# Six raw weight buffers instead of four for the expert blocks, with the attention's raw weights loaded in the middle of the blocks

## The chip, the cores and the metric

The kernel runs on 8 cores of one Trainium2 chip, four cores to a die. A core has five engines (TensorE, VectorE, ScalarE, GpSimd as POOL, and SyncE as SP, which here only issues transfers) and 16 DMA engines that serve all its queues. The metric is the device time in microseconds of the slowest core.

## What is computed

Two layers over x (4, 512, 512) with a context of (4, 512, 128). The second step, a mixture of experts, is what the change is about:

```
x = x + tanh(g_xattn[0]) * graph(ctx, layernorm(x))           # top-k search over similarities
h = layernorm(x)
routed = sum over the 2 chosen of 8 experts: w * ((silu(h Wg) * (h Wu)) Wd)     # hidden 256
shared = (silu(h Sg) * (h Su)) Sd                              # hidden 512
x = x + tanh(g_ffn[0]) * (routed + shared)
x = x + tanh(g_xattn[1]) * softmax(layernorm(similarities of x and ctx))
x = x + tanh(g_ffn[1]) * (x + gated mlp, modulated by a causal attention with Wq, Wk, Wv, Wo)
```

## The kernel before

Each pair of cores shares one of the four batch elements, and each core computes all of its 512 tokens (four tiles of 128 partitions) up to the attention. The phases run one after the other in every engine's program: graph, moe, kv, attention, mlp. Every engine executes its own list in order and meets the others at semaphores.

Expert weights come in units. A unit is one expert, or half of the shared expert: gate, up and down weights laid out as one tile of 128 x 3072 float32, 1536 KB, loaded by one transfer. Units 0 and 1 are the shared halves, 2 to 9 the eight experts (blocks 0 to 7), 10 to 16 the extra blocks (8 to 14), whose expert is known only after routing, so that POOL gathers them with an indirect DMA (`load_extra`, L890). A unit lands in a raw buffer (`unit_raw`). ScalarE copies it to a rounded tile (`unit_hi`, L266 for gate and up, L270 for down), and VectorE or POOL subtract to get the rest (`unit_lo`, L275). Only then may the raw buffer be written again: `raw_free` waits for the three subtractions of the last unit that used the buffer. There are two hi/lo pairs, so splitting runs two units ahead of use.

There are six raw buffers. Numbers 0 and 1 have memory of their own. Number 2 lies over `at_w`, whose place the graph phase uses as scratch. Numbers 3 and 4 lie over the first three quarters of `at_raw`, where the attention's raw matrices go. Number 5 lies over the transposed tokens `xT_hi`, which the shared units read. Before, the blocks rotate over 0, 5, 1 and 2, and only the later MLP uses 3 and 4.

A block takes 128 rows of `rows_by_expert` in DRAM. GpSimd scatters the normalised tokens there (`place`, L880). SP loads block b's rows with `stage` into one of four `bl_kept` tiles (L899) and stores the block's result with `store` (L904). TensorE transposes the rows (`turn_rows`, L923), then runs gate/up (L952), turns the hidden values and runs down (L999). VectorE's `hidden_lo` (L986) runs once per block and serves below as the block's clock. TensorE's loop for block b is: gate/up of b+1, turn of hidden b, `turn_rows` of b+2, down of b. ScalarE's loop splits gate/up of unit b+5 after `rows_hi` of b+2. The result tile is one of two, so block b+2's output waits for block b's store.

SP's list is what the change rewrites. In the graph phase it loads the inputs, units 0 and 1, issues the clearing of `rows_by_expert` (3840 KB, L871), and then loads the four attention matrices of 1024 KB each and three small vectors (`att.load`, L1311 to L1315). In the moe phase it waits for the end of the graph, loads units 2, 3 and 5, stages four blocks, waits for the shared gate/up products, loads unit 4, and enters a loop over the blocks in which it loads unit b+6, stages block b+4 and stores block b. `slot_done` waits until the last unit of a buffer has been split. After the blocks, the first attention matrices are scaled by ScalarE in the last turns (L1327), and the rest is wanted in the kv phase.

Of the kernel before, what the change touches and what calls it, by code (L numbers as in the profile page):

```python
# [49 lines left out]
E_ = 8  # L50
# [6 lines left out]
SHARED = 2  # L57
# [5 lines left out]
F_ = 2048  # L63
MLP_UNITS = F_ // UH
RAWS = 6
BLOCK_RAWS = (0, 5, 1, 2)
MLP_RAWS = (0, 1, 3, 4)
STAGED = 4

# [60 lines left out]
def build_program(nc, i, out):  # L130


    with ExitStack() as ctx:
        place = {}

        def sb(name, shape, dt=F32):
            place[name] = -(-nc.sbuf_base // 32) * 32
            return ctx.enter_context(nc.sbuf_tensor(name, shape, dt))

        def over(name, shape, dt, under, words=0):  # L140

            return nc.alloc_sbuf_tensor_at(name, shape, dt, offset=place[under] + 4 * words)

        def sem(name):
            return ctx.enter_context(nc.semaphore(name))

        bank = ctx.enter_context(nc.psum_tensor("bank", [P, 8, 512], F32))
        g = dict(
            over=over, i=i, out=out, bank=bank, x=sb("x", [P, T, D]), ident=sb("ident", [P, P]),
            gates=sb("gates", [P, 8]), tg=sb("tg", [P, 4]), stats=sb("stats", [P, T, 6]), mv=sb("mv", [P, T, 2]),  # L150
            rstd=sb("rstd", [P, T]), nmr=sb("nmr", [P, T]), var=sb("var_eps", [P, T]), nmean=sb("minus_mean", [P, T]),
            minus_half=sb("minus_half", [P, T]),
            n_sc=sb("n_scale", [P, T]), n_bi=sb("n_bias", [P, T]), mod=sb("mod", [P, SLOTS, RK]),
            r_sc=sb("r_scale", [P, T]), r_bi=sb("r_bias", [P, T]),
            ctxT=sb("ctxT", [C, N]), gamma=sb("kv_gamma", [P, N]), beta=sb("kv_beta", [P, N]),
            kvT=sb("kvT", [C, N]), kv=sb("kv", [P, T, C]), kv_bk=sb("kv_bk", [C, 1]),
            rw=sb("router_w", [P, DC, E_]),

            raw=[sb(f"unit_raw{p}", [P, UW]) for p in range(2)],
            w_hi=[sb(f"unit_hi{p}", [P, UW], F32R) for p in range(2)],  # L160
            w_lo=[sb(f"unit_lo{p}", [P, UW], F32R) for p in range(2)],
            xT_hi=sb("xT_hi", [P, DC * N], F32R), xT_lo=sb("xT_lo", [P, DC * N], F32R),
            sil=sb("silu", [P, 2, 512]), hid=sb("hidden", [P, 2, 512]),
            h_hi=sb("h_hi", [P, 2, 1024], F32R), h_lo=sb("h_lo", [P, 2, 1024], F32R),
            vector_chain=Count(sem("vector_chain")), pool_chain=Count(sem("pool_chain")),
            raw_in=[sem(f"unit_raw{p}_arrived") for p in range(RAWS)],
            extra_in={p: sem(f"unit_raw{p}_gathered") for p in BLOCK_RAWS},
            gate_h=sem("unit_gate_hi_ready"), gate_l=sem("unit_gate_lo_ready"),
            up_h=sem("unit_up_hi_ready"), up_l=sem("unit_up_lo_ready"),
            d_h=sem("unit_down_hi_ready"), d_l=sem("unit_down_lo_ready"),  # L170
            kv_in=sem("kv_weights_arrived"),
        )
        att = AttentionWeights(sb, sem)
        g["ml"] = mlp_operands(sb, sem, g)

        g["raw"] += [over("unit_raw2", [P, UW], F32, "at_w")]
        g["raw"] += [over(f"unit_raw{p}", [P, UW], F32, "at_raw", (p - 3) * UW) for p in (3, 4)]
        g["raw"] += [over("unit_raw5", [P, UW], F32, "xT_hi")]
        g["rows"] = nc.dram_tensor("rows_by_expert", (BLOCKS * P, D), F32).ap()
        g["found"] = nc.dram_tensor("outputs_by_expert", (BLOCKS * P, D), F32).ap()  # L180
        phases = [phase(sb, sem, g, att) for phase in (phase_graph, phase_moe, phase_kv, phase_attention, phase_mlp)]
        with nc.Block() as block:
            @block.sync
            def _(sp):
                for phase in phases:
                    phase["sync"](sp)

            @block.gpsimd
            def _(pool):
                for phase in phases:  # L190
                    phase["gpsimd"](pool)

            @block.tensor
            def _(pe):
                for phase in phases:
                    phase["tensor"](pe)

            @block.scalar
            def _(act):
                for phase in phases:  # L200
                    phase["scalar"](act)

            @block.vector
            def _(dve):
                for phase in phases:
                    phase["vector"](dve)
# [14 lines left out]
def raw_of(u):  # L221

    if u >= MLP_FIRST:
        return MLP_RAWS[(u - MLP_FIRST) % len(MLP_RAWS)]
    return u if u < 3 else BLOCK_RAWS[(u - 3) % len(BLOCK_RAWS)]


def raw_arrived(g, u):

    loads = sum(raw_of(w) == raw_of(u) and is_extra(w) == is_extra(u) for w in range(u + 1))  # L230
    return (g["extra_in"] if is_extra(u) else g["raw_in"])[raw_of(u)], 16 * loads


def raw_free(eng, g, u):

    last = max((w for w in range(u) if raw_of(w) == raw_of(u)), default=-1)
    for done in (g["gate_l"], g["up_l"], g["d_l"]):
        at_least(eng, done, last + 1)


def slot_done(eng, g, p):

    last = max(w for w in range(MLP_FIRST) if raw_of(w) == p)
    for done in (g["gate_l"], g["up_l"], g["d_l"]):
        eng.wait_ge(done, last + 1)


def unit_load(sp, g, u):

    raw_free(sp, g, u)  # L250
    if u < MLP_FIRST:
        src = g["i"]["moe_w"][E_ + u if u < SHARED else u - SHARED]
    else:
        src = g["i"]["mlp_w"][u - MLP_FIRST]
    sp.dma_start(g["raw"][raw_of(u)][:], src).then_inc(raw_arrived(g, u)[0], 16)
# [75 lines left out]
def phase_graph(sb, sem, g, att):  # L331
    i, x, bank, ident, gates, tg = g["i"], g["x"], g["bank"], g["ident"], g["gates"], g["tg"]
# [60 lines left out]
    def sync(sp):  # L393
        sp.dma_start(wq[:], i["gr_Wq"]).then_inc(w_in, 16)
        sp.dma_start(wk[:], i["gr_Wk"]).then_inc(w_in, 16)
        sp.dma_start(ctxT[:], i["ctxT"]).then_inc(c_in, 16)
        for t in range(T):
            sp.dma_start(x[:, t, :], i["x"][t]).then_inc(x_in, 16)
        for k, (src, n) in enumerate(((i["g_xattn"], 2), (i["g_ffn"], 2), (i["gr_gamma"], 1))):
            sp.dma_start(gates[:, 2 * k:2 * k + n], src.partition_broadcast(P)).then_inc(g_in, 16)  # L400
        sp.dma_start(kv_wk[:], i["kv_WkT"]).then_inc(g_in, 16)
        sp.dma_start(g["kv_bk"][:], i["kv_bk"].unsqueeze(1)).then_inc(g_in, 16)
        unit_load(sp, g, 0)
        sp.dma_start(g["gamma"][:], i["kv_gamma"].partition_broadcast(P)).then_inc(g["kv_in"], 16)
        sp.dma_start(g["beta"][:], i["kv_beta"].partition_broadcast(P)).then_inc(g["kv_in"], 16)
        sp.dma_start(g["rw"][:], i["router_w"].rearrange("(c p) e -> p c e", p=P)).then_inc(g["kv_in"], 16)
        unit_load(sp, g, 1)
        g["blocks"].clear(sp)
        att.load(sp, i)

    def tensor(pe):

# [607 lines left out]
def phase_moe(s_, sem, g, att):  # L1020
# [21 lines left out]
    units = Units(sem, "moe", g, range(SHARED), range(T), (xT_hi, xT_lo), lambda u, t: tg[:, 2:3])  # L1042
# [12 lines left out]
    def sync(sp):  # L1055

        sp.wait_ge(g["graph_x"], T)
        unit_load(sp, g, 2)
        unit_load(sp, g, 3)
        unit_load(sp, g, 5)  # L1060
        for b in range(STAGED):
            blocks.stage(sp, b)

        units.u_ps.wait(sp, 2 * units.groups)
        unit_load(sp, g, 4)
        for b in range(BLOCKS):
            u = b + 6
            if u < SHARED + E_:
                unit_load(sp, g, u)
            if b + STAGED < BLOCKS:  # L1070
                blocks.stage(sp, b + STAGED)
            blocks.store(sp, b)
# [216 lines left out]
class AttentionWeights:  # L1289
# [19 lines left out]
    def load(self, sp, i):  # L1309
        for k, (name, s) in enumerate((("WqT", self.q_in), ("WkT", self.q_in), ("Wo", self.v_in), ("Wv", self.v_in))):  # L1310
            sp.dma_start(self.raw[:, k, :].rearrange("p (c o) -> p c o", c=DC),  # L1311
                         i[name].rearrange("(c p) o -> p c o", p=P)).then_inc(s, 16)
        sp.dma_start(self.A[:], i["A"].rearrange("(c p) r -> p c r", p=P)).then_inc(self.small_in, 16)
        sp.dma_start(self.ln1[:], i["ln1_w"]).then_inc(self.small_in, 16)
        sp.dma_start(self.ln2[:], i["ln2_w"]).then_inc(self.small_in, 16)  # L1315
# [1001 lines left out]
```

## Time and profile before

| | us |
|---|---|
| median of 3 runs | 431.04 |
| lowest and highest | 429.05, 440.68 |
| profiled execution, its own time | 432.75 |
| span of its slowest core (core 1) | 430.9 |
| spans of the eight cores | 423.7 to 430.9 |
| busy on core 1: PE, DVE, ACT, POOL | 316.0, 294.0, 239.0, 137.5 |

The profile is one execution on core 1. The page shows each engine's busy share in 40 slices of 10.8 us. The chain of waits follows the work back from the last instruction. Timelines give the start of an instruction in microseconds from the start of the span, how long it took, its line, and in brackets how long its engine sat idle before it and what ended that. DMA share is the mean busy share of the 16 DMA engines. A landing time runs from the issue of a transfer until its data is in place.

### The profile page before, as it was taken

The page shows a single profiled execution, that of the slowest core. Times are in us where ns is not written, and L with a number is a line of the kernel's source. Part 1 is how long each engine was busy: PE and PEld are TensorE (multiplying, and loading weights), DVE is VectorE, ACT ScalarE, POOL GpSimd, SP SyncE. Part 2 cuts the span into 40 slices and gives each one's busy share as a digit, 9 for nine tenths or more (in the row PEclk, how much of TensorE's full clock was granted, in tenths as well). Part 3 has the DMA queues.
Part 4 walks back from the last instruction along what each step waited for, and adds up shares of the span by engine and source line. Part 5 has one row for each costly group of instructions (what it writes and reads, how often), then busy time and mean ns, then how long its engine had stood idle before and what let it go on. Part 6 is the DMA issues. An engine that isn't in the chain of part 4 may idle for free.

```text
span 430.9 us, 5297 instructions; the slowest of 8 cores (423.7 to 430.9 us)
## 1 busy us (share of the span) xinstructions
PE 316.0 (73%) x1686; PEld 267.1 (62%) x1686; DVE 294.0 (68%) x662; ACT 239.0 (55%) x414; POOL 137.5 (32%) x299
## 2 busy tenths in 40 slices
PE   4500006799898996996840698897798789999996
PEld 1200005378677774775620577697798789999995
DVE  0799998757577886767544779443668865756653
ACT  2789992547427875857736446831067465435520
POOL 4377760427000030110007453553057221422400
PEclk9955556589889999998985595699669698889999
DMA  5899800445793999998115540179820056551001
GB/s 138 272 326 243 264 1 0 148 147 140 255 293 129 300 337 316 342 332 289 51 48 152 152 184 2 31 214 211 188 53 3 0 189 250 166 210 67 2 0 49
DMA packets 18651, 69.93 MB, mean 162 GB/s; under 512 B 3914, under 2 KB 4362, under 8 KB 14730
## 3 DMA queue, kind: packets, MB, share of 16 engines
q1 hardware_dynamic: 15984, 52.07, 39.6%
q0 software_dynamic: 2640, 17.53, 12.7%
q8 instruction: 13, 0.21, 0.2%
q14 instruction: 14, 0.11, 0.1%
HBM read 54.35 MB, written 10.49 MB: 150 GB/s over the span
## 4 chain that ended last, share of the span: by engine, by line
PE 47%; DVE 21%; DMA 11%; ACT 5%; issue 5%; SPq 5%; POOL 4%; ACTq 0%; POOLq 0%; DVEq 0%
PE bank L628 12%; DVE gr_junk L549 8%; PE bank L658 7%; DMA unit_raw<-in_moe_w,ro_weights_at 6%; PE bank L952 5%; SPq L1703 4%; PE bank L999 4%; PE bank L1832 3%; PE bank L1926 3%; PE bank L1911 2%; POOL rows_by_expert L880 2%; POOL bl_back L913 2%; DMA rows_by_expert<-bl_kept,ro_at 1%; PE bank L420 1%; PE bank L434 1%
## 5 line engine op out<-in xcount | busy, mean ns | idle before, releaser
L275 DVE TENSOR_TENSOR unit_lo<-unit_raw,unit_hi 128x1024 fp32r<-128x1024 f32 x65 | 81.2, 1283 | 14.8 <-ACT unit_hi L266 9.6
L266 ACT ACTIVATE unit_hi<-unit_raw 128x1024 fp32r<-128x1024 f32 x50 | 50.1, 1052 | 14.1 <-DMA unit_raw<-in_moe_w,ro_weights_at 11.0
L275 POOL TENSOR_TENSOR unit_lo<-unit_raw,unit_hi 128x1024 fp32r<-128x1024 f32 x10 | 25.0, 2500 | 61.4 <-ACT unit_hi L266 61.3
L434 PE MATMUL bank<-ident,gr_sim 128*128 128x128 f32 x32 | 6.6, 400 | 47.4 <-DVE gr_sim L571 47.4
L628 PE MATMUL bank<-ml_xT_hi,unit_hi 128*128 128x256 f32 x128 | 37.5, 293 | 0.0
L628 PE MATMUL bank<-ml_xT_hi,unit_lo 128*128 128x256 f32 x128 | 37.4, 292 | 0.0
L628 PE MATMUL bank<-ml_xT_lo,unit_hi 128*128 128x256 f32 x128 | 37.4, 292 | 0.0
L462 ACT ACTIVATE gr_junk<-gr_sim,gr_mid 128x512 bf16<-128x512 f32 x48 | 34.7, 723 | 3.9 <-POOL gr_mid L504 1.4
L434 PEld LDWEIGHTS bank<-ident,gr_sim 128*128 128x128 f32 x32 | 6.4, 311 | 47.6 <-issue 47.6
L890 POOL DMA_INDIRECT unit_raw<-in_moe_w,ro_weights_at x7 | 8.9, 1269 | 75.3 <-DVE unit_lo L275 75.3
L270 ACT ACTIVATE unit_hi<-unit_raw 128x1024 fp32r<-128x1024 f32 x25 | 26.4, 1054 | 10.4 <-PE bank L658 10.4
L999 PE MATMUL bank<-unit_hi,bl_hT_hi 128*128 128x512 f32 x30 | 14.2, 472 | 18.0 <-DVE bl_hT_lo L986 18.0
L672 ACT ACTIVATE h_hi<-hidden 128x512 fp32r<-128x512 f32 x12 | 7.6, 632 | 35.2 <-DVE hidden L710 35.2
L628 PEld LDWEIGHTS bank<-ml_xT_lo,unit_hi 128*128 128x128 f32 x128 | 25.7, 201 | 0.2
L628 PEld LDWEIGHTS bank<-ml_xT_hi,unit_hi 128*128 128x128 f32 x128 | 25.6, 200 | 0.2
L628 PEld LDWEIGHTS bank<-ml_xT_hi,unit_lo 128*128 128x128 f32 x128 | 25.7, 201 | 0.0
L952 PE MATMUL bank<-unit_hi,bl_xT_hi 128*128 128x512 f32 x60 | 24.3, 406 | 0.0
L952 PE MATMUL bank<-unit_hi,bl_xT_lo 128*128 128x512 f32 x60 | 24.0, 400 | 0.0
L952 PE MATMUL bank<-unit_lo,bl_xT_hi 128*128 128x512 f32 x60 | 24.0, 399 | 0.0
L2082 DVE TENSOR_REDUCE at_max<-bank 128x1 f32<-128x256 f32 (+1 forms) x32 | 16.6, 550 | 9.3 <-PE bank L1887 9.1
L2017 ACT ACTIVATE at_probsT<-bank 128x768 f32<-128x768 f32 x16 | 13.0, 811 | 16.0 <-PE bank L1915 16.0
L731 DVE SCALAR_TENSOR_TENSOR x<-bank,tg,x 128x512 f32<-128x512 f32 x24 | 17.4, 746 | 5.2 <-PE bank L658 5.1
(334 smaller groups left out, 987.0 us busy)
## 6 DMA issues: line engine op xcount, KB each, us to landing
unit_raw<-in_moe_w SPq DMA_DIRECT2D x10, 1536.0 KB, 9.5
unit_raw<-in_mlp_w SPq DMA_DIRECT2D x8, 1536.0 KB, 7.8
rows_by_expert<-bl_kept SPq DMA_DIRECT2D x1, 3840.0 KB, 28.5
bl_kept<-rows_by_expert SPq DMA_DIRECT2D x15, 256.0 KB, 8.9
outputs_by_expert<-bl_out SPq DMA_DIRECT2D x15, 256.0 KB, 4.5
at_K<-h_hi SPq DMA_DIRECT2D x8, 256.0 KB, 4.5
unit_hi<-in_values POOLq DMA_DIRECT2D x1, 1056.0 KB, 6.4
unit_lo<-in_values POOLq DMA_DIRECT2D x1, 1056.0 KB, 9.2
```

What stands on the lines that cost most here:

```text
L266: act.activation(g["w_hi"][buffer_of(u)][:, part], raw[:, part], ACT.Copy).then_inc(ready, 1)
L270: act.activation(g["w_hi"][buffer_of(u)][:, DOWN], raw_ready(act, g, u)[:, DOWN], ACT.Copy).then_inc(g["d_h"], 1)
L275: return eng.tensor_tensor(g["w_lo"][buffer_of(u)][:, part], g["raw"][raw_of(u)][:, part], g["w_hi"][buffer_of(u)][:, part].bitcast(F32), ...
L434: last = pe.matmul(bank[:, t, q * P:(q + 1) * P], S[:, q, t * P:(t + 1) * P], ident[:], start=True, stop=True)
L462: act.activation(junk[:, t, :], S[:, t, :], ACT.Sign, bias=mid[:, t:t + 1], scale=-1.0, accum_out=cnt[:, t:t + 1]).then_inc(cnt_s, 1)
L549: last = dve.tensor_scalar(junk[:, t, :], S[:, t, :], now[:, t:t + 1], None, ALU.is_ge, ALU.add, accum_out=cnt[:, t:t + 1])
L628: last = pe.matmul(to, w[:, at:at + P], a[:, d, :], start=m == 0 and (k == 0 or not more), stop=m == len(passes) - 1 and not more)
L658: last = pe.matmul(g["bank"][:, 4 + at % 4, :], a[:, h, c * n + j * P:c * n + (j + 1) * P], w[:, GU + c * D:GU + (c + 1) * D], start=m == ...
L731: self.acc_r.mark(dve.scalar_tensor_tensor(x[:, t, :], g["bank"][:, 4 + (J * u + j) % 4, :], self.scale(u, t), x[:, t, :], ALU.mult, ALU.add))
L952: last = pe.matmul(to, a[:, d, :], both, start=m == 0, stop=m == len(passes) - 1)
L999: last = pe.matmul(g["bank"][:, 6 + b % 2, :], a[:, c, :], w[:, GU + c * D:GU + (c + 1) * D], start=m == 0, stop=m == len(passes) - 1)
L1703: sp.dma_start(full[k * HD:(k + 1) * HD, own, :].bitcast(F32), part[hp].bitcast(F32)).then_inc(placed[j], 16)
```

## The change

The blocks rotate over all six raw buffers, in an order written out by hand, so that the units of blocks 0 and 1 can land in buffers 3 and 4 during the graph phase. Extra blocks still use 0, 1, 2 and 5. Since buffers 3 and 4 lie where the attention's matrices go, these four loads leave the graph phase. SP issues them in turn 8 of its loop over blocks, after it has waited for the last unit in buffer 4, ahead of that turn's stage and store. The three small vectors stay in the graph phase. In the moe phase, units 4 and 6 are loaded after the graph, unit 5 as soon as the shared gate/up products are done, then the first four stages, then unit 7; the loop loads unit b+8.

```diff
-BLOCK_RAWS = (0, 5, 1, 2)
+BLOCK_RAWS = (0, 1, 3, 4, 2, 5, 0, 1, 3, 4, 2, 5, 0, 1, 2, 5, 0)
+EXTRA_RAWS = (0, 1, 2, 5)
...
-            extra_in={p: sem(f"unit_raw{p}_gathered") for p in BLOCK_RAWS},
+            extra_in={p: sem(f"unit_raw{p}_gathered") for p in EXTRA_RAWS},
...
-    return u if u < 3 else BLOCK_RAWS[(u - 3) % len(BLOCK_RAWS)]
+    return BLOCK_RAWS[u]
...
         g["blocks"].clear(sp)
-        att.load(sp, i)
+        unit_load(sp, g, 2)
+        unit_load(sp, g, 3)
+        att.load_small(sp, i)
...
         sp.wait_ge(g["graph_x"], T)
-        unit_load(sp, g, 2)
-        unit_load(sp, g, 3)
+        unit_load(sp, g, 4)
+        unit_load(sp, g, 6)
+
+        units.u_ps.wait(sp, 2 * units.groups)
         unit_load(sp, g, 5)
         for b in range(STAGED):
             blocks.stage(sp, b)
-
-        units.u_ps.wait(sp, 2 * units.groups)
-        unit_load(sp, g, 4)
+        unit_load(sp, g, 7)
         for b in range(BLOCKS):
-            u = b + 6
+            u = b + 8
             if u < SHARED + E_:
                 unit_load(sp, g, u)
+            if b == SHARED + E_ - 2:
+
+                slot_done(sp, g, 4)
+                att.load(sp, g["i"])
             if b + STAGED < BLOCKS:
                 blocks.stage(sp, b + STAGED)
             blocks.store(sp, b)
...
+    def load_small(self, sp, i):
         sp.dma_start(self.A[:], i["A"].rearrange("(c p) r -> p c r", p=P)).then_inc(self.small_in, 16)
         sp.dma_start(self.ln1[:], i["ln1_w"]).then_inc(self.small_in, 16)
         sp.dma_start(self.ln2[:], i["ln2_w"]).then_inc(self.small_in, 16)
```

## Rows read from the trace of the kernel before

**Rows 1.** The page: span, DMA engines in 40 slices, chain by engine
```profile
span 430.9 us, 5297 instructions; the slowest of 8 cores (423.7 to 430.9 us)
...
DMA  5899800445793999998115540179820056551001
...
PE 47%; DVE 21%; DMA 11%; ACT 5%; issue 5%; SPq 5%; POOL 4%; ACTq 0%; POOLq 0%; DVEq 0%
```

**Rows 2.** Chain that ended last, in order: start us, us, what
```profile
107.73 6.37 DMA rows_by_expert<-bl_kept,ro_at
114.49 4.86 DMA bl_kept<-rows_by_expert
...
134.03 1.66 PE bank L999 x6
...
153.71 12.72 DMA unit_raw<-in_moe_w,ro_weights_at
...
170.73 2.92 PE bank L999 x6
```

**Rows 3.** Timeline of VectorE: hidden_lo of blocks 0, 3, 10, 12, 14; one split
```profile
133.56 0.42 DVE L986 TENSOR_TENSOR bl_hT_lo<-bank,bl_hT_hi 128x256 fp32r<-128x256 f32 x1
...
150.16 0.42 DVE L986 TENSOR_TENSOR bl_hT_lo<-bank,bl_hT_hi 128x256 fp32r<-128x256 f32 x1 [0.67 <-ACT bl_hT_hi L981]
...
151.53 1.22 DVE L275 TENSOR_TENSOR unit_lo<-unit_raw,unit_hi 128x1024 fp32r<-128x1024 f32 x1
...
196.33 0.42 DVE L986 TENSOR_TENSOR bl_hT_lo<-bank,bl_hT_hi 128x256 fp32r<-128x256 f32 x1 [0.28 <-ACT bl_hT_hi L981]
...
209.02 0.42 DVE L986 TENSOR_TENSOR bl_hT_lo<-bank,bl_hT_hi 128x256 fp32r<-128x256 f32 x1 [0.71 <-ACT bl_hT_hi L981]
...
220.99 0.42 DVE L986 TENSOR_TENSOR bl_hT_lo<-bank,bl_hT_hi 128x256 fp32r<-128x256 f32 x1 [3.62 <-ACT bl_hT_hi L981]
```

**Rows 4.** Windows: stretch, length, busy us by engine, PEclk, DMA share, GB/s
```profile
40.00:54.00 14.00, 0.00 (x0) 0.00 (x0) 13.72 (x71) 12.84 (x32) 10.56 (x48) 0.50 0.85 260
150.00:160.00 10.00, 8.53 (x41) 6.82 (x40) 7.94 (x11) 6.87 (x12) 2.28 (x2) 1.00 0.98 329
160.00:170.00 10.00, 6.75 (x35) 5.24 (x33) 6.88 (x8) 6.44 (x11) 2.56 (x2) 1.00 1.01 320
170.00:180.00 10.00, 8.77 (x33) 7.00 (x34) 7.54 (x11) 7.39 (x12) 0.94 (x1) 0.83 1.01 334
```

**Rows 5.** Timeline of SP: issues of transfers
```profile
12.96 14.81 SPq L1311 DMA_DIRECT2D at_raw<-in_WqT  x1
...
136.41 0.33 SPq L904 DMA_DIRECT2D outputs_by_expert<-bl_out  x1
...
148.20 0.36 SPq L255 DMA_DIRECT2D unit_raw<-in_moe_w  x1
148.60 0.94 SPq L899 DMA_DIRECT2D bl_kept<-rows_by_expert  x1
...
161.37 0.55 SPq L899 DMA_DIRECT2D bl_kept<-rows_by_expert  x1
```

**Rows 6.** Timeline of TensorE: last shared gate/up, turns of blocks 0 and 2
```profile
110.47 0.43 PE L628 MATMUL bank<-xT_hi,unit_lo 128*128 128x512 f32 x1
...
118.48 0.72 PE L923 MATMUL bank<-ident,bl_kept 128*128 128x128 f32 x4 [1.28 <-DMA bl_kept<-rows_by_expert]
...
132.66 0.60 PE L923 MATMUL bank<-ident,bl_kept 128*128 128x128 f32 x4
```

**Rows 7.** Tile unit_raw, one load each: units 3, 7 and 9
```profile
DMA to landing us min/median/max: 7.9/7.9/7.9
...
DMA to landing us min/median/max: 7.2/7.2/7.2
...
DMA to landing us min/median/max: 10.2/10.2/10.2
```

**Rows 8.** Tile bl_kept, one load each: stage 7, then stage 9
```profile
DMA to landing us min/median/max: 10.9/10.9/10.9
...
DMA to landing us min/median/max: 14.6/14.6/14.6
```

## Prediction

> **What bounds the kernel now.** I read the page first, then the chain that ended last, then the timelines of the engines between 100 and 225 us, and last the transfers. The page shows no single bound: TensorE has 47% of the chain, VectorE 21%, transfers 11% [rows 1]. So the stage decides. The change touches the 15 expert blocks, about 127 to 224 us, and what feeds them.
>
> In the blocks the chain has gathers of raw weights on it, of 12.72 us and the like [rows 2]. A pace without such waits can be read too: hidden_lo, which each block runs once, starts at 133.56 in block 0 and at 150.16 in block 3, so a block takes (150.16 - 133.56) / 3 = 5.53 us. From block 3 to block 10 it is (196.33 - 150.16) / 7 = 6.60 us. From block 10 to 12 it is 12.69 us where two free blocks are 11.06. The last two blocks take 220.99 - 209.02 = 11.97 us, some 0.9 more than free ones, for the first attention weights that ScalarE scales in between [rows 3]. So blocks 3 to 12 lose 7 x 1.07 + 1.63 = 9.1 us.
>
> Why they lose it is seen in the windows: the 16 DMA engines are full from 150 to 200 us (share 0.98 to 1.01, 320 to 334 GB/s; three of the five windows of 10 us stand in [rows 4]). A block moves one unit of 1536 KB (1.573 MB) and two tiles of 256 KB (0.262 MB each): 2.10 MB, at 325 GB/s 6.45 us, more than the 5.53 us of its arithmetic. With four buffers the unit of a block can't be fetched long ahead, so this stretch runs at the transfers' pace. Outside it the engines stand idle: zeros from about 54 to 75 us in the page's DMA line [rows 1].
>
> **The change, part by part.**
>
> *Graph stage.* The four attention matrices (4 x 1.049 = 4.19 MB) leave it and units 2 and 3 (3.15 MB) come in, behind the same clearing write. SP spent 14.81 us issuing the first matrix, its queue being full [rows 5]; nothing waits behind SP there before 77 us, and the engines are only at 0.85 from 40 to 54 us [rows 4] and idle after. I cost this at nothing; the idle stretch covers it. The small vectors still go last, and nobody wants them before the blocks.
>
> *Before block 0.* Unit 5 now has the buffer that lies over the transposed tokens, so SP waits for the last shared gate/up matmul (start 110.47, so about 110.9 [rows 6]) and issues unit 5 at 111.0. The first four stage loads stand behind it in SP's queue. Before, they were issued when the scattered rows landed, at 114.1, and the first took 4.86 us; TensorE waited 1.28 us for it at 118.48 [rows 2, 6]. A unit alone takes 7.2 us (unit 7) to 7.9 us (unit 3) [rows 7], so unit 5 lands at 118.2 to 118.9, and a 256 KB tile behind a unit lands about 1 us later (unit 9: issued 148.20, 10.2 us, so 158.4; stage 7: issued 148.60, 10.9 us, so 159.5) [rows 5, 7, 8]. The first tile is then there at about 119.3 instead of 118.4: +0.9 us. Ends: +0.4 (7.2 us and 0.7 us behind) and +1.7 (7.9 and 1.2). A gain is excluded, as unit 5 can't start sooner. All blocks shift by this: block b starts hidden_lo at H(b) = 134.46 + 5.53 b.
>
> *Blocks 0 to 7.* Units 2 to 8 are in, or on their way, before block 0 ends. A gather may go out once the buffer's old unit has been split; its last part is 151.53 + 1.22 in block 3 (2.6 us after hidden_lo), and the gather follows 1.0 us later at 153.71 [rows 2, 3]. So the gather of unit 10, which now follows unit 4 instead of unit 6, goes out at H(1) + 3.6 = 143.6, ten us earlier. ScalarE wants unit 10 in block 5, near H(5) = 162.1: 18.5 us, against 12.72 us for a gather in a full queue [rows 2]. Units 11 to 13 have the same. I cost their waits at nothing. What pays for it is the backlog: transfers of 6.45 us per block against 5.53 grow it by 0.9 us a block, about 4 us by block 7, inside the spare 6 us. If that cover goes (stage tiles starve beside the gathers), the four blocks run at 6.45 us: +3.7 us, the upper end here. Left free, block 10 would come at 134.46 + 55.3 = 189.8 instead of 196.33.
>
> *The attention matrices in the middle.* In the loop's turn 8, after the store of block 7, SP issues all four, and only then stage 12, store 8, and so on. Store 0 went out at 136.41, 2.85 us after its hidden_lo [rows 3, 5]; store 7 so goes out at H(7) + 2.85 = 176.0, the matrices from 176.4. SP's later tiles stand behind them: the pair of landings above shows that order. Beside them POOL's gathers run on the same engines: units 14, 15 and 16 keep a buffer four units back and go out at H(7), H(8), H(9) + 3.6, that is 176.8, 182.3 and 187.8. A full gather queue does not yield: stage 9, issued at 161.37 beside gathers, took 14.6 us for 256 KB [rows 5, 8]. So until stage 12 is in, the engines move 4.19 (matrices) + 3 x 1.573 (gathers) + 0.26 (stage 12) + 0.26 (store 7) = 9.44 MB, at 325 GB/s 29.0 us. Of a unit's 7.2 us, 4.84 us are bytes at this rate; I put half of the remaining 2.4 us ahead and half behind. From 176.0 + 1.2 the bytes flow, and stage 12 lands at 177.2 + 29.0 + 1.2 = 207.4. TensorE wants it in block 10, 0.9 us ahead of hidden_lo (132.66 against 133.56 in block 0) [rows 3, 6], so at 188.9: **a stall of 18.5 us**, with the turn of block 12 in front of the down product of block 10, and ScalarE and VectorE behind it.
>
> The Trainium skill (HBM Reference, Specifications) gives each core about 358 GB/s when both cores of a pair stream. By that price the 9.44 MB would take 26.4 us and the sum would be 2.6 us less. The windows here show 320 to 334 GB/s, and the sum keeps them.
>
> After the stall: H(10) = 207.4 + 0.9, two free blocks, then the last two at 11.97: H(14) = 208.3 + 11.06 + 11.97 = 231.3, where before it is 220.99: **+10.3 us**. TensorE has stood for 18 us and comes back at its lower clock: the down product after a wait took 2.92 us at 170.73 against 1.66 us at 134.03 [rows 2]; +1.3 us (nothing to 2.9, if the next products are slow as well). The two matrices of queries and keys are the first of the four and arrive ahead of stage 12; the values' matrices are wanted only after the blocks. What follows the blocks is unchanged.
>
> *Sum.* 10.3 + 1.3 = +11.6 us on the profiled execution's 432.75 us: 444.4. Its own time lies 1.7 us above the median of the runs (431.04), on which the sum would be 442.6. I forecast **443 us**.
> Ends: without the last gather in front of stage 12 (4.84 us less), 438; with the starved tiles (+3.7), 447 to 448.
>
> **Rivals.**
> 1. *The tile overtakes* (not slower). If stage 12 does not stand behind the matrices but takes what stage 9 took, it lands at 176.8 + 14.6 = 191.4, H(14) = 192.3 + 11.06 + 11.97 = 215.3: 5.7 us gained, 425 us on the median. It decides from the place where the tile lands before 197.1 (H(14) = 220.99). For it: the matrices are 2 KB rows, spread over engines that need not keep step. Against it: the two landings in [rows 7, 8]. With no stall at all H(14) would be 134.46 + 66.4 + 11.97 = 212.8, or 423 us; the change can't gain more. Chance 0.12.
> 2. *The matrices get through ahead of the gathers.* Then stage 12 lands after 4.72 MB, 14.5 us, at 192.9; but unit 14 waits as long and lands at 197.7, and ScalarE's split of it holds block 10 to about 202.6 (4.9 us later). H(14) = 225.6: with the clock 437 us. Against it: stage 9's 14.6 us. Chance 0.16.
> 3. *Stages starve earlier*, beside the four early gathers: the 3.7 us above come on top, 447 us. For it: the backlog; against: 6 us to spare. Chance 0.12.
>
> **Numbers.** Forecast 0.60, its own range 438 to 447. Range 430 to 449: it leaves out most of rival 1 and the top of rival 3. Two per cent (8.6 us) is about what a measurement of this kernel can tell from no change. Faster by more needs under 422.4, below even the version without any stall, so 0.04 for what I misread. Within 2% (to 439.7): rivals 1 and 2 and the foot of the forecast, 0.36. Slower 0.60.
>
> **What would show it.** In the profile after: TensorE's wait for bl_kept at the turn of block 12, some 15 to 20 us, right after four transfers into at_raw issued near 176 us; hidden_lo 5.5 us apart up to block 10; no wait of ScalarE for the gathers of units 10 to 13; a window from 177 to 206 us at share 1.0 and then idle engines; turn of block 0 about 1 us later than 118.48. I'm wrong if stage 12 lands before 197 us, or if the blocks lose their free pace before block 8.

## The result and the profile after

The changed kernel takes 449.79 us (median; 447.34 to 455.5), the kernel before 431.56 us on the same chip: a ratio of 1.0421, interval 1.0363 to 1.0478, so slower by 18 us. The prediction was 443, its range 430 to 449. The sign was right, the size 7 us too small.

In some executions one to four pairs of cores ran the blocks at a granted clock of about 0.81, with 6.21 us a block instead of 5.53, and more often with some kernels than with others (a mean clock below 0.80 on 29 of 80 cores in e2, on 4 of 104 in the kernel before beside it; why is not shown), so the whole time of e4, e9, e11 and e12 decides nothing below, and the table of stages counts only cores at 5.53 us a block.

The page of the slowest core after, core 5 (it answers to [rows 1]):

```profile
span 448.1 us, 5299 instructions; the slowest of 8 cores (437.8 to 448.1 us)
...
DMA  6898000535966995699211670046962019443001
...
PE 50%; DVE 19%; DMA 15%; ACT 5%; SPq 5%; issue 3%; POOL 2%; ACTq 0%; DVEq 0%; POOLq 0%
```

Transfers grew from 11% to 15% of the chain. The chain that ended last has the places (start us, us, what; [rows 2] before):

```profile
109.63 8.67 DMA bl_kept<-rows_by_expert
...
153.90 17.21 DMA bl_kept<-rows_by_expert
...
186.25 27.18 DMA bl_kept<-rows_by_expert
...
214.59 2.56 PE bank L1002 x6
```

Three loads of staged rows are on it, of stages 0, 8 and 12; there is no gather of weights in the blocks any more. The waits in the blocks (who waited for whom: us in total, times, longest):

```profile
PE bank L926 <- DMA bl_kept<-rows_by_expert: 27.5, 3, 19.1
...
ACT unit_hi L267 <- DMA unit_raw<-in_moe_w,ro_weights_at: 4.6, 1, 4.6
```

TensorE's longest is 19.1 us, for stage 12. On all eight cores it lies between 17.8 and 20.2 us. VectorE's hidden_lo, blocks 0, 6, 7, 10, 11 and 14 ([rows 3] before):

```profile
133.78 0.42 DVE L989 TENSOR_TENSOR bl_hT_lo<-bank,bl_hT_hi 128x256 fp32r<-128x256 f32 x1
...
167.65 0.42 DVE L989 TENSOR_TENSOR bl_hT_lo<-bank,bl_hT_hi 128x256 fp32r<-128x256 f32 x1 [1.33 <-ACT bl_hT_hi L984]
178.20 0.42 DVE L989 TENSOR_TENSOR bl_hT_lo<-bank,bl_hT_hi 128x256 fp32r<-128x256 f32 x1 [1.27 <-ACT bl_hT_hi L984]
...
198.29 0.42 DVE L989 TENSOR_TENSOR bl_hT_lo<-bank,bl_hT_hi 128x256 fp32r<-128x256 f32 x1 [0.28 <-ACT bl_hT_hi L984]
221.53 0.42 DVE L989 TENSOR_TENSOR bl_hT_lo<-bank,bl_hT_hi 128x256 fp32r<-128x256 f32 x1 [2.19 <-ACT bl_hT_hi L984]
...
239.02 0.42 DVE L989 TENSOR_TENSOR bl_hT_lo<-bank,bl_hT_hi 128x256 fp32r<-128x256 f32 x1 [3.63 <-ACT bl_hT_hi L984]
```

The first six intervals are nearly free (33.87 us for 33.2), block 6 to 7 takes 10.55 us, block 10 to 11 takes 23.24. Block 9 to 10 takes 9.05 us too, as ScalarE waits 4.6 us for the gather of unit 14; that costs nothing, since TensorE already stands waiting for stage 12 from 194.3 us on. SP's issues around the turn that holds the matrices ([rows 5] before):

```profile
181.33 0.32 SPq L907 DMA_DIRECT2D outputs_by_expert<-bl_out  x1
181.76 0.38 SPq L1318 DMA_DIRECT2D at_raw<-in_WqT  x1
182.19 1.43 SPq L1318 DMA_DIRECT2D at_raw<-in_WkT  x1
183.66 1.34 SPq L1318 DMA_DIRECT2D at_raw<-in_Wo  x1
185.04 1.16 SPq L1318 DMA_DIRECT2D at_raw<-in_Wv  x1
186.25 16.02 SPq L902 DMA_DIRECT2D bl_kept<-rows_by_expert  x1
```

Store 7, the four matrices, then stage 12, whose issue alone holds SP for 16.02 us and which lands at 186.25 + 27.18 = 213.43. GpSimd's gathers of units 10, 13 and 14:

```profile
142.85 1.05 POOL L893 DMA_INDIRECT unit_raw<-in_moe_w,ro_weights_at  x1 [35.38 <-DVE unit_lo L276]
...
159.38 1.08 POOL L893 DMA_INDIRECT unit_raw<-in_moe_w,ro_weights_at  x1 [4.45 <-DVE unit_lo L276]
181.65 1.08 POOL L893 DMA_INDIRECT unit_raw<-in_moe_w,ro_weights_at  x1 [21.19 <-DVE unit_lo L276]
```

And windows (columns as in [rows 4]):

```profile
160.00:170.00 10.00, 6.05 (x30) 4.62 (x28) 6.40 (x9) 5.13 (x9) 0.47 (x1) 1.00 1.00 320
170.00:185.00 15.00, 12.85 (x55) 10.36 (x56) 10.22 (x13) 10.21 (x16) 1.08 (x1) 0.89 0.40 125
185.00:200.00 15.00, 8.83 (x42) 6.93 (x40) 9.28 (x12) 7.91 (x13) 2.01 (x2) 0.95 0.99 329
200.00:213.00 13.00, 0.00 (x0) 0.00 (x0) 0.00 (x0) 0.00 (x0) 0.00 (x0) 0.50 1.01 355
```

On this core the DMA engines are full up to 170 us, then for 15 us at 0.40, since four gathers are in and the fifth waits 21.19 us for a free buffer; then everything comes at once, with 13 us in which no compute engine does anything. The bytes fetched early bought an idle stretch right in front of the place where the forecast's 9.44 MB are asked for together.

**By stage.** hidden_lo's starts cut the span in five parts; one profiled execution of each kernel, means over the cores at 5.53 us a block, in us (e1 to e13 are the experiments). A free stretch of ten blocks is 55.3, of one block 5.5.

```
kernel (cores counted)                     start of 0   0 to 10   10 to 11   11 to 14    rest   span
before (8)                                   130.9       63.3        6.2       18.0     208.8   427.2
after (8)                                    132.9       58.8       24.1       17.7     208.7   442.2
after again, e5 (8)                          132.7       59.3       23.7       17.8     208.8   442.4
e3  four buffers, matrices in the middle (8) 130.0       63.7       25.2       17.8     209.7   446.3
e9  gathers held back (6)                    134.0       59.9       25.8       17.9     209.2   446.7
e11 three matrices in turn 8 (2)             131.1       59.5       20.1       17.5     209.0   437.2
e12 matrices in turn 9 (4)                   132.8       57.0        7.7       33.1     207.5   437.9
e10 by GpSimd, same place (8)                132.7       69.5        7.8       17.5     208.4   436.0
e1  matrices behind stage 14 (6)             132.9       58.9        6.5       21.7     209.4   429.2
e2  by GpSimd, last (8)                      132.5       57.5        6.4       19.9     208.2   424.5
e6  the same, stages a turn earlier (6)      133.1       55.9        6.5       18.9     209.1   423.4
e8  the same, Wv in the graph stage (8)      132.6       56.3        6.4       18.6     207.9   421.8
e13 the same, first stages first (8)         127.5       60.4        6.2       18.5     208.3   421.0
```

So the mean core loses 15.0 us: block 0 starts 2.0 later, the ten blocks gain 4.5, the stall costs 17.9. Block 9 to 10 takes 7.6 us on the mean; the 2.1 us above a free block lie in front of the stall and make its column shorter by as much. After the blocks nothing changes (208.8 and 208.7).

### The profile page after: what moved, and what is told of

It reads as the page before. It is cut to its first block, busy times and chain, and to the rows that moved or that the text cites. A ratio compares the mean times of both kernels' runs of the same rounds, so it can differ in the third digit from the quotient of the medians.

```text
span 448.1 us, 5299 instructions; the slowest of 8 cores (437.8 to 448.1 us)
## 1 busy us (share of the span) xinstructions
PE 313.2 (70%) x1686; PEld 264.0 (59%) x1686; DVE 296.3 (66%) x662; ACT 239.3 (53%) x414; POOL 136.5 (30%) x299
## 4 chain that ended last, share of the span: by engine, by line
PE 50%; DVE 19%; DMA 15%; ACT 5%; SPq 5%; issue 3%; POOL 2%; ACTq 0%; DVEq 0%; POOLq 0%
PE bank L631 16%; DMA bl_kept<-rows_by_expert 12%; DVE gr_junk L552 7%; PE bank L661 6%; PE bank L955 5%; PE bank L1002 5%; SPq L1712 4%; PE bank L1935 3%; PE bank L1841 2%; PE bank L1920 2%; POOL bl_back L916 2%; DVE unit_lo L276 2%; PE bank L423 1%; PE bank L437 1%; PE bank L1449 1%
## 5 line engine op out<-in xcount | busy, mean ns | idle before, releaser
L276 DVE TENSOR_TENSOR unit_lo<-unit_raw,unit_hi 128x1024 fp32r<-128x1024 f32 x65 | 82.9, 1316 | 9.8 <-ACT unit_hi L271 5.1
L276 POOL TENSOR_TENSOR unit_lo<-unit_raw,unit_hi 128x1024 fp32r<-128x1024 f32 x10 | 25.2, 2523 | 58.3 <-ACT unit_hi L267 58.3
L893 POOL DMA_INDIRECT unit_raw<-in_moe_w,ro_weights_at x7 | 7.4, 1055 | 78.8 <-DVE unit_lo L276 78.8
L926 PE MATMUL bank<-ident,bl_kept 128*128 128x128 f32 x60 | 10.7, 313 | 27.5 <-DMA bl_kept<-rows_by_expert 27.5
L939 DVE TENSOR_TENSOR bl_xT_lo<-bank,bl_xT_hi 128x512 fp32r<-128x512 f32 x15 | 10.4, 692 | 23.4 <-ACT bl_xT_hi L934 23.3
L631 PEld LDWEIGHTS bank<-ml_xT_lo,unit_hi 128*128 128x128 f32 x128 | 24.8, 194 | 0.2
L926 PEld LDWEIGHTS bank<-ident,bl_kept 128*128 128x128 f32 x60 | 7.9, 158 | 28.6 <-DMA bl_kept<-rows_by_expert 24.4
L631 PEld LDWEIGHTS bank<-ml_xT_hi,unit_lo 128*128 128x128 f32 x128 | 24.7, 193 | 0.0
L916 POOL DMA_INDIRECT bl_back<-outputs_by_expert,ro_at x8 | 8.2, 1021 | 53.6 <-DMA outputs_by_expert<-bl_out 51.7
L955 PE MATMUL bank<-unit_hi,bl_xT_hi 128*128 128x512 f32 x60 | 23.9, 399 | 0.0
L955 PE MATMUL bank<-unit_lo,bl_xT_hi 128*128 128x512 f32 x60 | 23.7, 395 | 0.0
## 6 DMA issues: line engine op xcount, KB each, us to landing
unit_raw<-in_moe_w SPq DMA_DIRECT2D x10, 1536.0 KB, 10.1
```

The lines of the kernel that those rows point to most:

```text
L276: return eng.tensor_tensor(g["w_lo"][buffer_of(u)][:, part], g["raw"][raw_of(u)][:, part], g["w_hi"][buffer_of(u)][:, part].bitcast(F32), ...
L631: last = pe.matmul(to, w[:, at:at + P], a[:, d, :], start=m == 0 and (k == 0 or not more), stop=m == len(passes) - 1 and not more)
L926: last = pe.transpose(bank[:, 2 + b % 2, c * P:(c + 1) * P], self.staged[b % STAGED][:, c * P:(c + 1) * P], self.g["ident"][:])
L955: last = pe.matmul(to, a[:, d, :], both, start=m == 0, stop=m == len(passes) - 1)
```

## Experiments

The theory after the result: the stall is the transfer time of what stands ahead of stage 12, and what came on top of the forecast are staged rows starved beside early gathers. The diffs show the lines that matter; `...` stands for helpers and for lines that only move. One slip first: where an expectation gives 9.44 MB for the matrices, or 2.36 MB for one, it is wrong. They are 4.19 MB in all, 1.05 MB each; 9.44 MB is the prediction's sum with gathers and tiles.

**e5, the changed kernel again**, on the chip of the second group of runs.

> The changed kernel, unaltered, beside the next three on one chip. Both theories: 447 to 453 us. Stage 12's rows end TensorE's longest wait (17 to 21 us) on every core; on some cores stage 8's rows are late as well, with 7 to 11 us from block 6's lo split to block 7's instead of 5.5.

449.76 us, ratio 1.0412 (1.0371 to 1.0452). The wait for stage 12 is 16.8 to 21.9 us, mean 18.9. Block 6 to 7 takes 5.5 to 10.1 us: the lateness of stage 8 is a matter of the core, and the slowest core (9.6 us there) is one that has it.

**e3, the matrices' place alone**: the kernel before, four buffers, matrices in turn 8.

```diff
@@ graph stage
-        att.load(sp, i)
+        att.load_small(sp, i)
@@ loop over the blocks, ahead of the stage
+            if b == SHARED + E_ - 2:
+                att.load(sp, g["i"])
...
```

> The kernel before, with its four buffers and its own order of loads, but with the four matrices issued in turn 8 of SP's loop as in the change; nothing takes their place in the graph stage. Theory A: store 7 at about 181 us, then 9.4 MB at 325 GB/s until stage 12 is in, so 211 us; block 12's turn waits some 15 us and the time is 442 to 450 us, as long as that of the change, six buffers or not. Rival C (the rotation over six buffers and the earlier gathers are what costs): 435 us or less.

453.7 us, ratio 1.0459 (1.0371 to 1.0548), above theory A's 442 to 450. Waits of core 2:

```profile
PE bank L923 <- DMA bl_kept<-rows_by_expert: 23.7, 4, 20.1
```

The stall is there in full with four buffers (18 to 22 us on all cores). The move of the matrices alone makes the loss; six buffers don't cause it and, on the mean core, give back 63.7 - 58.8 = 4.9 us in blocks 0 to 10.

**e11, fewer bytes ahead of stage 12.** Wv in the graph stage, where its quarter of the buffer lies under no unit buffer; its arrival is counted with the small vectors.

```diff
@@ graph stage
+        att.load(sp, i, slice(3, 4))
         att.load_small(sp, i)
@@ turn 8
-                att.load(sp, g["i"])
+                att.load(sp, g["i"], slice(0, 3))
...
```

> The changed kernel, but Wv is loaded in the graph stage (its quarter of the buffer lies under no unit buffer); WqT, WkT and Wo stay in turn 8 ahead of stage 12. Theory A (the stall is the transfer time of the bytes ahead of stage 12): 2.36 MB at 325 GB/s are 7.3 us less, stage 12's wait 11 to 13 us, time 440 to 444. Rival B (it is SyncE being held at its issue, or when the turn comes, not the bytes): 17 to 20 us as before, 447 to 452.

454.09 us. The two cores of the table waited 15.0 and 15.6 us for stage 12. The chain and the waits of one of them, core 1:

```profile
180.53 25.50 DMA bl_kept<-rows_by_expert
```
```profile
PE bank L927 <- DMA bl_kept<-rows_by_expert: 21.8, 3, 15.6
```

By the right size, 1.05 MB at 325 GB/s, 3.2 us should go: 18.9 - 3.2 = 15.7. It is the bytes (theory A), though not A's 11 to 13 us, which followed from the slip. Rival B's unchanged 17 to 20 us are excluded.

**e4, half of the matrices.**

```diff
@@ turn 8
-                att.load(sp, g["i"])
+                att.load(sp, g["i"], slice(0, 2))
@@ behind the last store
+        att.load(sp, g["i"], slice(2, 4))
...
```

> The changed kernel with only the queries' and keys' matrices (2.10 MB) issued in turn 8 and the other two after the last store. Theory A with bytes as the price: 6.5 us less in front of stage 12, its wait 12 to 14 us instead of 18 to 20, time 441 to 445 us; the other two matrices land before the kv stage wants them. If the wait did not go by bytes but by turns between the queues (each 2 KB row of the matrices waiting for a 12 KB row of a gather), the wait falls less, 3 us or so, since the gathers of units 14 to 16 have to pass in any case: 446 to 448 us.

455.52 us. The wait for stage 12 fell to 7.2 to 12.4 us, mean 10.7. Two matrices are 6.5 us, which leaves 12.4; store 7 and the need lie three blocks apart, which took 0.68 us more each, so 2.0 us, which leaves 10.4. So leaving out half of the matrices took some 6 us from the wait, not the 3 of the other expectation. The other two matrices now meet the gathers that bring the outputs back, for which VectorE waits 11 to 15 us instead of 8.5.

**e12, one turn later.**

```diff
-            if b == SHARED + E_ - 2:
+            if b == SHARED + E_ - 1:
```

> The changed kernel with the matrices one turn later, ahead of stage 13 instead of stage 12. Theory A (the stall is the queue's time less the lead of the rows behind it, and one turn later the store that opens the turn and the need both come 5.5 us later): the same 17 to 20 us, now at stage 13, time 446 to 452. Rival B (each turn later gives back a block, as more of the gathers are done by then and the matrices have the DMA engines for themselves): 10 to 14 us, time 440 to 445.

452.87 us. On the four cores of the table the wait, now for stage 13, is 14.0 to 16.3 us, mean 15.4, between the two expectations. An estimate by bytes comes near: a turn later about one gather less (1.573 MB, 4.8 us) is still under way, so 18.9 - 4.8 = 14.1. The matrices don't get the engines for themselves, but the lump is smaller.

**e10, another queue, the same place.** GpSimd issues the matrices between the gathers of units 13 and 14.

```diff
@@ SP's turn 8
-            if b == SHARED + E_ - 2:
...
-                slot_done(sp, g, 4)
-                att.load(sp, g["i"])
@@ GpSimd's gathers
         for u in range(SHARED + E_, MLP_FIRST):
+            if u == SHARED + E_ + 4:
+                slot_done(pool, g, 4)
+                att.load(pool, g["i"])
             blocks.load_extra(pool, u)
```

> The changed kernel with the four matrices in the same stretch of the blocks, but issued by GpSimd between the gathers of units 13 and 14, from about 171 us, instead of by SyncE ahead of stage 12. Theory A (stage 12 is late because it stands behind 9.44 MB in SyncE's own queue): no core waits over 6 us for stage 12, time 428 to 436. Rival B (the 9.44 MB fill the DMA engines, whoever issues them): waits of 10 us and more for stages 11 to 13 or for the gathers of units 14 to 16, time 438 to 447.

446.56 us, ratio 1.0332 (1.0236 to 1.0427). The chain and the waits of core 5:

```profile
180.70 20.73 DMA unit_raw<-in_moe_w,ro_weights_at
```
```profile
ACT unit_hi L267 <- DMA unit_raw<-in_moe_w,ro_weights_at: 12.4, 1, 12.4
...
PE bank L926 <- DMA bl_kept<-rows_by_expert: 7.1, 2, 4.2
```

No core waits for stage 12 any more (the 4.2 us here are the wait for the first tile, ahead of block 0), but a gather behind the matrices takes 20.73 us, and ScalarE waits 9.9 to 13.2 us for it on all cores. Rival B: the queue decides who waits, the bytes decide how long. The Trainium skill (DMA: Bandwidth & Descriptors, Issuing engines are not separate DMA queues) says that transfers of different issuers share the 16 engines and interleave; these rows agree. It is still 442.4 - 436.0 = 6.4 us better on the mean core. On core 5 the matrices go out at 175.25 us instead of 181.76, and the window from 170 to 185 us is at share 0.80 instead of 0.40, so a part of the idle stretch is used; that this makes all of the 6.4 us is not shown.

**e9, the early gathers held back** until the splits of units 6 to 9, as with four buffers.

```diff
         raw_free(pool, g, u)
+        for done in (g["gate_l"], g["up_l"], g["d_l"]):
+            at_least(pool, done, u - 3)
```

> The changed kernel, but the four gathers of units 10 to 13 wait for the splits of units 6 to 9, as with four buffers; the matrices stay in turn 8. Theory A (what came on top of the stall at block 12 is that four 1.57 MB gathers leave 8 to 10 us earlier and starve the staged rows of block 8): block 6's lo split to block 7's falls back to 5.5 to 6.5 us on the slowest core, the stall at stage 12 stays at 17 to 20 us, time 441 to 446. Rival B (the bytes are the same, a gather held back only lies ahead of stage 12 later): stage 8 in time, stage 12 later by what was saved, time 447 to 452.

455.17 us. Waits of core 0:

```profile
PE bank L928 <- DMA bl_kept<-rows_by_expert: 24.9, 2, 20.7
...
ACT unit_hi L267 <- DMA unit_raw<-in_moe_w,ro_weights_at: 7.0, 3, 3.4
```

TensorE waits for stage 8 on no core any more (block 6 to 7 takes 6.3 us on the mean, 7.4 in e5), as theory A says, but blocks 0 to 10 take 59.9 us, not less than e5's 59.3: ScalarE now waits for the gathers, 5 to 7.5 us by core (1.5 to 5.1 in e5). From block 10 to 11 they take 25.8 instead of 23.7, which is B's mechanism. Both expectations of the time are missed. So the early gathers are what stage 8 met, but holding them back gains nothing: with full engines either the weights or the rows are late.

**e1, e2 and e6, the matrices behind all that the blocks need.** First (e1) by SP, after stage 14:

```diff
             if b + STAGED < BLOCKS:
                 blocks.stage(sp, b + STAGED)
+            if b == BLOCKS - STAGED:
+                slot_done(sp, g, 4)
+                att.load(sp, g["i"])
...
```

> The changed kernel with the four attention matrices issued in turn 11 of SP's loop, after stage 14, instead of in turn 8 ahead of stage 12. Theory A (the 18 to 20 us wait of block 12's turn is its place behind 4.19 MB in SP's queue): that wait is gone, hidden_lo of blocks 8 to 14 runs at 5.5 us, last hidden_lo about 217 us on the slowest core, time 425 to 432 us. Rival B (the DMA engines can't carry the extra bytes in the blocks, whatever the order): stores 11 to 14 and the queries' matrices are late instead, and the time stays above 437 us. What is left of the gap to a free run is the wait at stage 8, in front of which nothing changes: 0 to 5 us by core.

438.86 us, ratio 1.0114 (1.0055 to 1.0173). The stall is gone (10 to 11 takes 6.5 us); blocks 11 to 14 take 3.7 us longer than before. There ScalarE waits 3.3 to 4.7 us for a store behind the matrices, to have its output buffer back, on five of the six cores of the table, and on core 5 instead 4.3 us for WkT. On core 4:

```profile
ACT bl_out L1010 <- DMA outputs_by_expert<-bl_out: 5.0, 2, 4.7
```

So B's late stores are there, but they cost less than B says: the median is above its 437, the mean core at 429.2, 2 us above before. Then (e2) by GpSimd, behind the last gather:

```diff
         for u in range(SHARED + E_, MLP_FIRST):
             blocks.load_extra(pool, u)
+        slot_done(pool, g, 4)
+        att.load(pool, g["i"])
...
```

> The changed kernel with the four attention matrices issued by POOL after its last gather, so that they queue behind the gathers and SP's stages and stores have their queue for themselves. Same bytes in the same stretch. Theory A (place in SP's queue): no wait of block 12's turn above 3 us, time 424 to 432 us. Rival B (bytes): the wait at stages 12 to 14 only gets shorter, and the time is above 437 us.

437.72 us, ratio 1.0060 (1.0001 to 1.0120): the median just above B's 437, the ratio between the two expectations. The chain and the waits of its slowest core, 4:

```profile
154.76 16.57 DMA bl_kept<-rows_by_expert
```
```profile
PE bank L926 <- DMA bl_kept<-rows_by_expert: 7.7, 3, 3.9
```

What is left is stage 8, for which TensorE waits on five of the eight cores: block 6 to 7 takes 7.5 us on the mean, 10.2 on core 4. So each block's rows are asked for one turn earlier, the only difference of the next run (e6):

```diff
-            if b + STAGED < BLOCKS:
-                blocks.stage(sp, b + STAGED)
+            if b == 0:
+                blocks.stage(sp, STAGED)
+            if b + STAGED + 1 < BLOCKS:
+                blocks.stage(sp, b + STAGED + 1)
             blocks.store(sp, b)
```

> The matrices issued by GpSimd behind the last gather, and each block's staged rows asked for one turn earlier (5.5 us more lead). Theory A (late staged rows are the only thing that this order still loses in the blocks): stage 8's wait of 3 to 4 us and the 8 to 10 us between blocks 6 and 7 are gone, hidden_lo of block 14 starts 4 to 6 us earlier than with the matrices by GpSimd alone, time 425 to 430. Rival B (the DMA engines are full there, so the lateness moves to the gathers): ScalarE waits for the gathers instead, 431 to 436.

435.73 us; a ratio was not established. Between blocks 0 and 14 TensorE waits for staged rows on no core, block 6 to 7 now takes 5.8 us, and blocks 0 to 10 take 55.9, nearly the free pace. That settles what was late there: the staged rows lacked lead. ScalarE's waits for the gathers did not grow (B): 2.7 to 5.7 us by core, 2.4 to 6.5 in e2. But the time misses A's 425 to 430 and is B's; of the six cores of the table the slowest took 428.8 us.

**e8 and e13, towards a faster kernel.** With Wv in the graph stage on top (e8):

> As the run before (GpSimd issues, stages a turn earlier), but Wv is loaded in the graph stage, where its quarter of the buffer is not under a unit buffer; only WqT, WkT and Wo come behind the gathers. Theory A (each 2.36 MB taken out of the blocks gives back up to 7 us of DMA time where transfers set the end): 422 to 428, below the kernel before. Rival B (behind the last gather the transfers are hidden anyway): the same as the run before within 2 us.

434.73 us, ratio 1.0006 (0.9952 to 1.0061). Against e6 the mean core gains 1.6 us, within B's 2: behind the last gather the transfers are hidden. And (e13) with the first four stages ahead of unit 5, as before the change:

```diff
+        for b in range(STAGED):
+            blocks.stage(sp, b)
         units.u_ps.wait(sp, 2 * units.groups)
         unit_load(sp, g, 5)
-        for b in range(STAGED):
-            blocks.stage(sp, b)
         unit_load(sp, g, 7)
```

> Three matrices by GpSimd behind the gathers, Wv in the graph stage, stages a turn earlier, and now also the first four stages ahead of unit 5 in SyncE's queue, as with four buffers. Theory A (unit 5 ahead of the first stages costs block 0 about 2 us, the mean of hidden_lo's start over the cores): block 0 starts 1.5 to 2.5 us earlier on the mean of the cores, blocks as before it, time 426 to 430, faster than the kernel before by 0.3 to 1.5 per cent. Rival B (block 0's start is set by the routing; and unit 5 and 7, now later, hold blocks 3 to 5): block 0 within 1 us of the run without it, time 429 to 435.

433.11 us, ratio 0.9983 (0.9950 to 1.0017). Block 0 starts 5.1 us earlier, more than expected, yet blocks 0 to 10 give back 4.1. The chain and the waits of core 1 show how:

```profile
147.01 18.38 DMA outputs_by_expert<-bl_out
```
```profile
ACT bl_out L1011 <- DMA outputs_by_expert<-bl_out: 9.0, 2, 7.4
```

A store took 18.38 us, and ScalarE waited 7.4 us for the output buffer. So A's early start came and A's time did not; B's time came, by a store instead of units 5 and 7. Neither kernel can be told from the kernel before: with the stall and the late rows gone, the mean core gains 5 to 6 us in the table, but over all executions in which no core's mean clock is below 0.80 only 1.4 (e13, 423.5 against 424.9) to 2.6 us (e8, 422.8 against 425.5).

## Why the prediction was right and where it was wrong

**Right: the stall and its working.** "A stall of 18.5 us" was 19.1 us on core 5 and 18.9 on the mean of e5. Stage 12 was put 31.4 us after store 7; it came after 213.43 - 181.33 = 32.1 us. That the bytes ahead of it set the wait is shown by taking matrices out (18.9, 15.0 to 15.6, about 10.7 us for four, three, two) and by e12; that the place in the queue decides who pays, by e10. The sum was a little rougher than this shows: from 181.33 to 213.43 us the engines moved 10.08 MB, not 9.44, as the tiles behind stage 12 were under way too. Rival 1 (the tile overtakes) fell on every core. Rival 2 (matrices ahead of the gathers) fell too: the three gathers beside them took 12.8 to 14.1 us on core 5. The Trainium skill (HBM Reference, Specifications) gives each core about 358 GB/s when both cores of a pair stream; an estimate by that figure would have put the landing 2.6 us earlier than the sum, and it came 0.7 us later. The window after 200 us, with 355 GB/s, comes near that figure, the one before it, with 329, does not.

**Right: what follows the stall.** From the landing to hidden_lo of block 14, 23.9 + 1.3 = 25.2 us were put, 25.6 it took, with the granted clock at 0.50 (1.2 GHz) from 200 to 213 us, in the wait. One detail was wrong: hidden_lo of block 10 does not stand behind the turn (198.29, before the landing); the down product and block 11 do. The sum is the same.

**Wrong: blocks 0 to 7 at the free pace, with nothing for waits.** This is the step that failed. "I cost their waits at nothing" was said of the gathers, and for them it held; the staged rows got nothing with them, and stage 8 cost 5.0 us. hidden_lo of block 6 came at 167.65, forecast 134.46 + 33.2 = 167.6; block 7 at 178.20 instead of 173.2. From there the 5.0 us are carried on: store 7 at 181.33 (176.0), stage 12 at 213.43 (207.4), block 14 at 239.02 (231.3 + 1.3). The profiled execution came out at 449.94, the sum at 444.4. On the median 1.7 us more are missing: the forecast took them off because the profiled execution before lay that far above the median of its runs (432.75, 431.04); after the change it lay 0.15 above (449.94, 449.79). The term for the waits was called a spare of 6 us against a backlog of 4, for the gathers; the tiles had no spare. The rows for it were there: stage 8 goes out about 0.4 us after store 3, at 154.3 by the forecast's own pace, and is wanted at block 6's turn, 166.7. That is 12.4 us, and stage 9 took 14.6 us beside gathers [rows 8]. It took 17.21. Rival 3 named this and came on top, at 5 us instead of 3.7, with a chance of 0.12 that was too low. e6 shows the cause, since lead alone takes the wait away on every core; e9 shows what the rows met, since it is gone too when the four gathers are held back.

On this pace of tiles beside gathers, the Trainium skill (DMA: Bandwidth & Descriptors, Queues, rings and completion order) has each DMA engine take turns between queues by whole packets. A tile that took 3.0 us with the engines mostly idle (stage 11 on core 5) and 17.21 us beside gathers would fit that, but no run here shows the turns themselves.

**Wrong in part: one core for eight.** The prediction read core 1, the slowest before. It was the fastest after (437.8 us): its stage 8 was in time, and its block 0 began 2.3 us ahead of core 5's. Which cores starve differs (blocks 6 to 7: 5.5 to 10.6 us over the two profiled executions, e5's being the second), but in both the slowest core was one that did, and the slowest sets the time. The trace of the kernel before had the warning, on another core than the one that was read. On core 5 the rows of stage 7 took 16.4 us to land, and TensorE waited for them:

```profile
162.99 1.12 PE L923 MATMUL bank<-ident,bl_kept 128*128 128x128 f32 x4 [4.15 <-DMA bl_kept<-rows_by_expert]
```

**Mis-sized: block 0, "+0.9".** On the mean it is 2.0 us; TensorE waits 2.0 to 4.0 us for the first tile, after at most 1.83 before. On the slowest core the start, 133.78, lies 0.7 us below the forecast:

```profile
118.43 1.98 PE L926 MATMUL bank<-ident,bl_kept 128*128 128x128 f32 x8 [3.77 <-DMA bl_kept<-rows_by_expert]
```

e13 suggests that this is hardly a loss: taken away, most of it comes back in the blocks. The graph stage's nothing shows no loss either: the first stages went out at 109.0 to 111.7 us, before at 111.1 to 114.7.

## What to carry to other kernels

A load moved into a stretch where the DMA engines are full costs its bytes there, and whatever stands behind it in its queue pays; changing the issuing engine in the same place (e10) changed who paid and gave back less than half of the loss; a place behind all that the blocks need (e2, e6) gave back all of it on the mean core. Before costing a wait at nothing, set the lead of every small transfer (issue to need) against the longest time that one of its kind took beside the big ones, not only that of the big ones themselves, and on every core of the trace. With eight cores, price a wait that may or may not come as one that comes, since the slowest core sets the time.

## What was not expected of the hardware

From issue to landing a tile of 256 KB took on core 5 anything from 3.0 us (stage 11) to 27.18 us (stage 12): up to 17.21 beside gathers of 1536 KB, and on all cores 20.7 to 25.7 with two matrices ahead of it as well (e4), up to 29.9 with three (e11) and up to 29.3 with four. One store of the same size took 18.38 us in e13.

Issuing can itself be long: SP stood 16.02 us at the issue of stage 12 behind four matrices, and the store behind it went out only at 202.31 us. Behind two matrices (e4) the same issue took 0.50 to 1.15 us. And the rate of full engines is not one number: 320 GB/s from 160 to 170 us, 329 from 185 to 200 and 355 from 200 to 213, at shares of 0.99 to 1.01.
